# A macaron block with sparse experts on one core: scatter indices, weight reloads, low parts and attention order changed

## The diff under test

- Rows are scattered to the expert buffer with a fixed id in them, so that both copies of a token go out without rewriting columns of the row between them; VectorE works out the output row of each tile's products. The routing weight is multiplied in at the final combination, not in the tile.
- The split gate and up weights are no longer written to DRAM. The raw ones are loaded again ahead of the second loop and split again.
- The low parts of experts 3 to 7 are made between the tiles of the loop; the loop waits for each expert's, not for all.
- The second chunk of the down product and the scores use all 128 partitions (48 and 64 before), with zeros in the added rows.
- 56 matmuls on zeros follow the first loop on TensorE.
- In attention the window selection, the maximum and the split each handle four heads in one instruction; transposes and values run one unit later; the loops over units are unrolled.
- In both fronts hidden steps of the shared MLP move ahead of parts of the routing; the second front's first half of routing and its first hidden steps come earlier.

```diff
-            def load_expert(e):
+            def load_gate_up(e, there):
                 for b, r, n, o in expert_runs(e):
                     src = w_blocks[:, SH_BLOCKS + b, 0:GU].rearrange("p (q n) -> p q n", q=2 * HC)
                     dst = graw[:, e, :].rearrange("p (q n) -> p q n", q=2 * HC)
-                    sp.dma_start(dst[:, :, o:o + n], src[:, :, r:r + n]).then_inc(s_ew[e], 16)
+                    sp.dma_start(dst[:, :, o:o + n], src[:, :, r:r + n]).then_inc(there, 16)
+            def load_expert(e):
+                load_gate_up(e, s_ew[e])
...
-            def store_gate_up():
-                sp.wait_ge(s_eh, E)
-                sp.wait_ge(s_el, E)
-                for w, v in ((0, gul), (1, guh)):
-                    sp.dma_start(gate_up_parts[:, w, :], v[:].bitcast(F32).rearrange("p e n -> p (e n)")).then_inc(s_gs, 16)
...
-                    if f == 0 and s == XG + 2:
-                        store_gate_up()
...
+                for g in range(2):
+                    rows = slice(2 * GR * g, 2 * GR * (g + 1))
+                    sp.dma_start(kring[rows, k, :, g, (P if alone else 0):2 * P].bitcast(F32), keys[rows, :, w].bitcast(F32))\
+                      .then_inc(s_tkeys[k], 16)
...
-            sp.wait_ge(s_gs, 32)
-            fetch_gate_up(0, gul, 0, E)
-            fetch_gate_up(1, guh, 0, EARLY)
-            sp.wait_ge(s_qk[1], UNITS)
-            fetch_gate_up(1, guh, EARLY, E)
+            for e in range(E):
+                load_gate_up(e, s_gr[e])
             routed(1)
...
-            def mark_rows(n, a, t, z):
-                pool.tensor_copy(xa[:, t:z, C_ID].bitcast(I32), iw[:, a, t:z, 0].bitcast(I32))
-                pool.tensor_copy(xa[:, t:z, C_CW], iw[:, a, t:z, 1]).then_inc(s_ids, 1)
-                pool.wait_ge(s_ids, n)
             def scatter_tile(a, t, done):
                 pool.indirect_dma_start(xg_dram, bass.IndirectOffsetOnAxis(ap=idx[:, a, t:t + 1].bitcast(U32), axis=0),
                                         xa[:, t, :], None, bounds_check=EMPTY - 1, oob_is_err=False).then_inc(done, 16)
             def scatter_half(f, h):
-                n = 3 * (2 * f + h)
                 pool.wait_ge(s_slot, 2 * f + h + 1)
-                mark_rows(n + 1, 0, HT * h, HT * (h + 1))
                 for t in range(HT * h, HT * (h + 1)):
                     scatter_tile(0, t, s_sca[t // 2])
-                for b in (2 * h, 2 * h + 1):
-                    pool.wait_ge(s_sca[b], 2 * 16 * (f + 1))
-                    mark_rows(n + 2 + b % 2, 1, 2 * b, 2 * b + 2)
-                    for t in (2 * b, 2 * b + 1):
-                        scatter_tile(1, t, s_scb[b])
+                    scatter_tile(1, t, s_scb[t // 2])
...
+            for g in range(2):
+                other = slice(2 * GR * (1 - g), 2 * GR * (2 - g))
+                pool.memset(kring[other, :, :, g, :].bitcast(F32), 0.0).then_inc(s_krz, 1)
+                pool.wait_ge(s_krz, g + 1)
...
+            def gate_up_high(e):
+                act.wait_ge(s_gr[e], 16 * len(expert_runs(e)))
+                act.activation(guh[:, e, :], graw[:, e, :], ACT.Copy).then_inc(s_eh, 1)
...
+                for c in range(2):
+                    w = dnw[:, bass.ds(e, 1), c, :, :].rearrange("p a w n -> p (a w n)")
                     cs = slice(c * P, (c + 1) * P)
-                    pe.matmul(bank[s % 2], uh[0:rows, s % 2, cs], w, start=c == 0, stop=c == 1, skip_group_check=True)
-                    i = pe.matmul(bank[s % 2][:, 0:H], ul[0:rows, s % 2, cs], w[:, 0:H], start=False, stop=c == 1, skip_group_check=True)
+                    pe.matmul(bank[s % 2], uh[:, s % 2, cs], w, start=c == 0, stop=c == 1, skip_group_check=True)
+                    i = pe.matmul(bank[s % 2][:, 0:H], ul[:, s % 2, cs], w[:, 0:H], start=False, stop=c == 1, skip_group_check=True)
                 i.then_inc(s_dn, 1)
...
-                if f == 0:
-                    pe.wait_ge(s_el, E)
-                else:
-                    pe.wait_ge(s_gr, 3 * 16)
...
+            for n in range(FILL):
+                pe.matmul(bank[7], zeros[:, 0:P], zeros[:], start=True, stop=True)
             pe.wait_ge(s_al, 4)
...
-                    q = qring[rows, r, g // 2, h * P:(h + 1) * P]
+                    q = qring[:, r, g // 2, h * P:(h + 1) * P]
...
                     else:
-                        i = pe.matmul(b[:, lo:lo + 2 * P], q, kring[rows, r, g // 2, :], start=True, stop=True)
-                    if h % 2:
-                        i.then_inc(s_qk[h // 2], 1)
+                        i = pe.matmul(b[:, lo:lo + 2 * P], q, kring[:, r, g // 2, g % 2, :], start=True, stop=True)
+                i.then_inc(s_qk, 1)
...
+                if u >= 2:
+                    turn(u - 2, u % 2, u < 4)
+                if u % 4 == 2 and t >= 0:
+                    turn_sums(t)
+                if u >= 3:
+                    unit_values(u - 3)
+                if u % 4 == 2 and t >= 1:
+                    project(t - 1)
+            def unit_values(u):
+                values(u // 8, u % 4, u % 2, u // 4 % 2, u < 4)
...
+            def gate_up_low(e):
+                dve.wait_ge(s_eh, E + e + 1)
+                dve.tensor_tensor(gul[:, e, :], graw[:, e, :], guh[:, e, :].bitcast(F32), ALU.subtract).then_inc(s_el, 1)
+            def weights_low(f, e):
+                if f == 0:
+                    expert_low(e)
+                else:
+                    gate_up_low(e)
...
-                dve.scalar_tensor_tensor(out=hr[:, s % 2, 0:I_MOE], in0=bank[4 + s % 2][:, I_MOE:EG], scalar=xg[:, s % XG, C_CW:C_CW + 1],
-                                         in1=sg[:, s % 2, :], op0=ALU.mult, op1=ALU.mult).then_inc(s_m, 1)
+                dve.tensor_tensor(hr[:, s % 2, 0:I_MOE], bank[4 + s % 2][:, I_MOE:EG], sg[:, s % 2, :], ALU.mult).then_inc(s_m, 1)
...
+                dve.scalar_tensor_tensor(out=yi[:, s % YR:s % YR + 1], in0=xg[:, s % XG, C_S0:C_S0 + 1], scalar=rowp[:, f, s:s + 1],
+                                         in1=xg[:, s % XG, C_ID:C_ID + 1], op0=ALU.not_equal, op1=ALU.add)
                 dve.tensor_tensor(y[:, s % YR, :], bank[s % 2][:, 0:H], y[:, s % YR, :], ALU.add).then_inc(s_y, 1)
...
+                for a in range(TOPK):
+                    for t in (2 * b, 2 * b + 1):
+                        i = dve.scalar_tensor_tensor(out=x[:, t, :], in0=yab[:, b, t % 2, a, :], scalar=wts[:, a, t:t + 1],
+                                                     in1=x[:, t, :], op0=ALU.mult, op1=ALU.add)
+                    if a == 0:
+                        link(i)
+                i.then_inc(s_fin, 1)
...
             def ffn(f):
-                first = f == 0
-                route_probs(f, 1)
-                route_groups(f, 1)
-                shared_hidden(f, 0)
                 route_experts(f, 1)
+                shared_low(f, 1)
+                shared_hidden(f, 2)
+                route_slots(f, 1)
+                shared_low(f, 2)
+                shared_hidden(f, 3)
+                route_tiles(f)
+                shared_low(f, 3)
+                add_shared(f, 0)
+                route_weights(f, 0)
+                weights_low(f, 0)
+                shared_step(f, 4)
                 route_weights(f, 1)
-                shared_hidden(f, 1)
-                route_slots(f, 1)
-                route_tiles(f)
-                shared_low(f, 0)
-                shared_low(f, 1)
-                shared_step(f, 2)
-                if first:
-                    expert_low(0)
-                shared_step(f, 3)
-                add_shared(f, 0)
-                if first:
-                    expert_low(1)
-                    expert_low(2)
-                shared_step(f, 4)
-                if first:
-                    expert_low(3)
-                    expert_low(4)
+                weights_low(f, 1)
                 shared_step(f, 5)
-                if first:
-                    expert_low(5)
-                    expert_low(6)
-                    expert_low(7)
+                weights_low(f, 2)
                 add_shared(f, 1)
...
+                    if READY + i < E:
+                        weights_low(f, READY + i)
...
-            route_weights(0, 0)
             route_slots(0, 0)
+            shared_hidden(0, 0)
+            route_probs(0, 1)
+            shared_hidden(0, 1)
+            shared_low(0, 0)
+            route_groups(0, 1)
...
                 u, s = 8 * j + k, k % 2
-                for b in range(2):
-                    v = bank[2 * s + b].rearrange("p (h w k) -> p h w k", h=2, w=2)
-                    dve.wait_ge(s_qk[b], u + 1)
-                    dve.memset(idle[:, 2 * s + b:2 * s + b + 1], 0.0)
-                    dve.copy_predicated(v[:, :, 0, :], sel_q[:].bitcast(I32), v[:, :, 1, :]).then_inc(s_sel, 1)
-                for b in range(2):
-                    v = bank[2 * s + b].rearrange("p (h w k) -> p h w k", h=2, w=2)
-                    dve.wait_ge(s_sel, 2 * u + b + 1)
```

(172 more changed lines are left out.)

214 lines of the change are left out of this document (103 added, 111 removed).

## The computation

```python
x = x + 0.5 * ffn(layernorm(x)); x = x + attn(layernorm(x)); x = x + 0.5 * ffn(layernorm(x))

def ffn(x):    # 8 experts of 176 hidden units, 2 per token; a shared MLP of 352 units
    scores = sigmoid(x @ rw.T); sfc = scores + bias
    # best 2 of 4 groups by summed sfc, best 2 experts within them; weights scores/sum*2.5
    routed = sum over experts e of cw[:, e] * ((silu(x @ gw[e].T) * (x @ uw[e].T)) @ dw[e].T)
    return routed + (silu(x @ sgw.T) * (x @ suw.T)) @ sdw.T

def attn(x):   # 16 heads of 16, 4 key/value groups, window of 128
    p = softmax(where(0 <= i - j < 128, q @ k.T / 4, -1e30))
    return (p @ v) @ Wo + bo
```

## Where the time went without the edit

| | |
|---|---|
| time, median of three | 418.98 us |
| profiled execution | 421.75 us, span 419.8 us |
| busy: TensorE (PE) | 325.2 us (77%) |
| busy: VectorE (DVE) | 272.9 us (65%) |
| busy: ScalarE (ACT) | 192.4 us (46%) |
| busy: GpSimd (POOL) | 176.3 us (42%) |
| mean granted TensorE clock | 0.859 of full speed |
| chain that ended last | PE 46%, DVE 30%, issue 11%, DMA 8%, ACT 3% |

### Profiler output for the unedited kernel

The page is one execution under the profiler, slowest core; times in us unless marked ns, Lnnn a source line. Parts: engine busy times, 40 slices in busy tenths (PEclk is TensorE's granted clock), DMA queues, the critical chain, the costliest instruction groups (busy, mean ns, idle before and its releaser), DMA issues.

```text
span 419.8 us, 7135 instructions
## 1 busy us (share of the span) xinstructions
PE 325.2 (77%) x1712; PEld 254.7 (61%) x1712; DVE 272.9 (65%) x817; ACT 192.4 (46%) x626; POOL 176.3 (42%) x294
## 2 busy tenths in 40 slices
PE   5867648980999607989999998888664969999940
PEld 2755637760777406866677776667453967788720
DVE  5887685560366457565988889896867325666625
ACT  2232552650355402665877777664131214555520
POOL 7225670271143402257567666444057401433440
PEclk9598688995599855895999998999958889999985
DMA  7984413189122050233423332653013430333208
GB/s 246 221 201 168 166 67 101 41 333 359 35 80 90 21 200 8 82 88 89 119 62 86 87 87 75 216 246 105 0 55 113 144 98 14 91 105 90 88 15 296
DMA packets 53011, 50.26 MB, mean 120 GB/s; under 512 B 21227, under 2 KB 49263, under 8 KB 52208
## 3 DMA queue, kind: packets, MB, share of 16 engines
q1 hardware_dynamic: 49232, 41.38, 32.2%
q0 software_dynamic: 3744, 8.47, 5.6%
HBM read 24.03 MB, written 19.37 MB: 103 GB/s over the span
## 4 chain that ended last, share of the span: by engine, by line
PE 46%; DVE 30%; issue 11%; DMA 8%; ACT 3%; POOL 1%; DVEq 0%; SPq 0%; POOLq 0%; ACTq 0%
PE psum L915 25%; PE psum L1014 6%; DVE nmax L1501 5%; DMA xg<-xg_dram 3%; DVE pall L1545 3%; PE psum L983 3%; PE psum L1015 2%; PE psum L1002 2%; PE psum L956 2%; DMA yab<-y_dram 2%; DMA y_dram<-y,xg 2%; DVE bst L1225 1%; DVE xa L1244 1%; DVE psum L1497 1%; PE psum L1084 1%
## 5 line engine op out<-in xcount | busy, mean ns | idle before, releaser
L564 POOL DMA_INDIRECT y_dram<-y,xg x46 | 44.9, 976 | 106.7 <-DVE y L1409 104.9
L833 ACT ACTIVATE prob<-psum,nmax 128x128 f32<-128x128 f32 x128 | 45.4, 379 | 2.8 <-DVE nmax L1501 2.8
L1014 PE MATMUL psum<-dnw,uh 128*128 x92 | 46.0, 500 | 0.2
L619 POOL TENSOR_SCALAR_AFFINE_SELECT pcur<-pall 128x512 fp32r<-128x512 f32 x64 | 40.6, 634 | 0.0
L547 POOL DMA_INDIRECT xg_dram<-xa,idx x32 | 33.4, 1044 | 16.3 <-POOL xa L543 9.0
L915 PE MATMUL psum<-guh,th 128*128 x92 | 34.5, 375 | 4.2 <-DVE tl L1392 3.9
L1399 DVE SCALAR_TENSOR_TENSOR hr<-psum,xg,sg 128x176 f32<-128x176 f32 x46 | 18.4, 400 | 26.5 <-ACT sg L713 26.5
L1409 DVE TENSOR_TENSOR y<-psum,y 128x256 f32<-128x256 f32 x46 | 19.5, 425 | 22.4 <-ACT y L728 22.4
L1497 DVE COPY_PREDICATED psum<-sel_q,psum 128x256 f32<-128x256 int32 x64 | 25.8, 442 | 11.0 <-issue 10.6
L845 ACT ACTIVATE pall<-psum 128x256 fp32r<-128x256 f32 x64 | 22.3, 385 | 21.9 <-PE psum L1127 21.0
L915 PE MATMUL psum<-shh,hh 128*128 128x256 f32 x48 | 17.1, 356 | 19.3 <-DVE hl L1371 19.3
(11 more groups left out here) (204 smaller groups left out, 961.2 us busy)
## 6 DMA issues: line engine op xcount, KB each, us to landing
xg<-xg_dram SPq DMA_DIRECT2D x46, 130.0 KB, 2.1
yab<-y_dram SPq DMA_DIRECT2D x8, 512.0 KB, 5.3
qring<-qs SPq DMA_DIRECT2D x64, 64.0 KB, 2.0
gu_dram<-gul SPq DMA_DIRECT2D x1, 2816.0 KB, 10.2
gu_dram<-guh SPq DMA_DIRECT2D x1, 2816.0 KB, 16.8
gul<-gu_dram SPq DMA_DIRECT2D x1, 2816.0 KB, 9.7
xg_dram<-padrow SPq DMA_DIRECT2D x17, 130.0 KB, 2.0
kring<-keys SPq DMA_DIRECT2D x7, 256.0 KB, 2.4
```

What stands on the lines that cost most here:

```text
L564: pool.indirect_dma_start(y_dram, bass.IndirectOffsetOnAxis(ap=xg[:, s % XG, C_ID:C_ID + 1].bitcast(U32), axis=0), y[:, s % YR, :], None, ...
L619: pool.affine_select(out=pcur[:, s, w, :].rearrange("p (h q) -> p h q", h=QG), in_=pall[:, s, w, :].rearrange("p (h q) -> p h q", h=QG), c ...
L833: i = act.activation(prob[:, s, h * P:(h + 1) * P], bank[2 * s + h // 2][:, lo:lo + P], ACT.Exp, bias=nmax[:, s, h:h + 1], accum_out=psums ...
L1014: pe.matmul(bank[s % 2], uh[0:rows, s % 2, cs], w, start=c == 0, stop=c == 1, skip_group_check=True)
```

## Measured

The kernel now needs 8.6% less time.

The changed kernel takes 383.40 us (median of four runs, 381.65 to 393.52) against 419.19 us, a ratio of 0.914 with a 95% interval of 0.9066 to 0.9215: 36 us faster. Runs taken together share a chip and are compared with each other; others are compared by their ratio to the kernel before, too.

A forecast was written before the change was run, and what follows sets the result against it. Stages have different limits: row fetches behind copies, clock, VectorE and then TensorE in attention. 419 - 14 - 8 - 9 - 5 - 4 + 1 = 380, with some overlap 382 us; range 369 to 396, faster 0.96.

The forecast's parts named there:

- minus 14: First expert loop on TensorE, 71.5 us: dropping the copies to DRAM ahead of the row fetches brings it to about 55.
- 2 us for the low parts: First loop: some 2 us lost to five experts' low parts between its first tiles, counted within minus 14.
- keeps its column count and so its time: Down products in the expert loops: same column count, so no change of time from using 128 rows.
- minus 6, and about 2 more: Projections after the first loop: 56 filler matmuls hold the clock, minus 6 us, and about 2 in the first attention units.
- minus 9, TensorE becomes the limit: Attention, 102 us: merged VectorE instructions and the lag save 9 us; TensorE, nearly as full, then limits.
- 0.3 us per unit: Attention: the part counted of some 0.5 us per unit saved on VectorE by merged selections and reductions.
- minus 5 and minus 4: Second front: earlier hidden steps fill the routing wait, despite new casts, minus 5 us; first front: no wait for low parts, minus 4.
- the first front's 4 us: First front: loses the wait for all eight low parts, minus 4 us.
- no change: Second expert loop, 55.0 us in the profile before: forecast change 0, as down products keep their time.
- +1: End of the kernel: the weighted combine adds about 1 us.
- a term of 8 us: Clock term: fillers hold the granted clock, 8 us off projections and first attention units.

## Looking back

### Why the total was right and several terms were not

I forecast 382 us, 369 to 396; it took 383.4. **Three things made the kernel faster**, each shown by undoing it alone: the copies of the split weights to DRAM no longer hold the first loop (put back: 400.46 us, 17.5 more than the changed kernel without its fillers, the 56 matmuls on zeros, took on the same chip; 16 by the ratios to the kernel before, 0.9518 against 0.914), the order of routing and hidden steps in the two fronts (put back: 397.64 us against 383.40, ratio 0.946 against 0.914), and the row count no longer changes inside a tile (48 rows again: 394.96 us against 382.98, 9 us by the ratios, 0.9359 against 0.914). These come to some 38 us by the ratios and 44 by the times where the kernel got 36 us faster; each is uncertain by some 5 us, they may overlap, and other terms gave something back.

- **The first loop, "minus 14": right in cause and nearly in size, but as a balance of terms that I had not seen.** It went from 67.5 us to 56.6 in the profile and 54.7 without fillers. The copies alone are worth 12.6 us of the loop (67.3 with them) and the rows 4.9 (59.6 with 48). I had the copies delay the fetches by standing ahead of them in the queue; put back, they held a scatter of GpSimd's queue as long (9.46 us) as a fetch (8.56 us), with the DMA engines 0.97 busy, so the order in one queue does not explain all of it. What came back: low parts between the tiles hold VectorE (ahead of the loop, the loop takes 51.7 us), and VectorE's new index instruction waits for GpSimd (without GpSimd's subtractions of low parts, 50.2). I had taken 2 us for the low parts; they cost the loop 3.0.
- **The down product, "keeps its column count and so its time": the step that failed.** The matmul on 48 rows behind one on 128 took 0.43 us, on 128 rows 0.23; the transposes of 128 rows behind it went from 0.37 to 0.22. That is 0.35 us per tile at equal columns, and a period of 2.11 instead of 2.46 us. With 128 rows alone the kernel before took 412.06 us (ratio 0.9705), and its second loop 47.0 us instead of 52.0. By durations, 496 ns for the 48-row matmul and 478 for the other, the profile before hid this; the chain of waits and the weight loads showed it, as the first load on each side of the change starts after 0.25 us without one. The Trainium skill's "TensorEngine Tiling (Array Packing)", section Key Properties, says that a change of the tiling mode drains TensorE. The trace fits this if 48 rows count as another mode than 128, which that section does not say; the 0.20 and 0.15 us would then be its size here.
- **The clock, "minus 6, and about 2 more": failed, no gain shown.** The fillers end 9 us before the projections start; the clock is 1.00 with them, 0.76 behind them, and 0.81 in the projections with or without them. Without them the kernel took 382.98 us. In two of six further traces with fillers the projections had 0.92, in the others 0.80 to 0.82; why is open.
- **Attention, "minus 9, TensorE becomes the limit": the size nearly right, the reason not.** Projections and attention fell by 5.0 us in the profile and 7.6 without fillers. Four units take 10.3 to 10.5 us there against 11.5 before. I had counted 0.3 us per unit of VectorE's instruction time; its busy time in attention fell by only 3 us in all, 0.09 per unit (88.8 us before, 85.8 after). What went are waits: of the chain of four units before, 41.7% was "issue", time in which an engine waited for nothing that the profile shows, and without fillers 3%. In one such stretch of 10.47 us the chain there goes through VectorE for 4.4 us, TensorE for 3.8 and ScalarE for 1.9, so no engine alone is the limit; with scores on 64 rows TensorE alone stands in the chain, and four units take 0.36 us more. Merging, lag and unrolling were not undone one by one, so which of them took the waits out is not shown.
- **The fronts, "minus 5 and minus 4": too small, by nearly half.** They fell by 7.7 us each without fillers. I ascribed the first front's 4 us to the dropped wait for all low parts. With the low parts ahead of the loop again, the front ends only 2.4 us later and the loop is 3.0 us shorter, so that is the smaller part and a trade. The order did most of it. With VectorE's routing ahead of the hidden steps, 36 matmuls come behind the routing instead of beside it, 7.1 us at a granted clock of 0.59 instead of 4.4 us at 1.00, and the fronts take 71.0 and 58.2 us, nearly as before (some 1.8 us of the first were lost ahead of the moved steps).
- **The second loop, "no change": 2.1 us shorter in the profile, 3.7 without fillers,** from the rows: on 48 rows again it takes 51.9 us. Some 18 steps had the full period before, which at 0.35 us each would give 6.3; in both traces the loop's chain now has waits for a scatter and the row fetch behind it.
- **The end, "+1":** +0.9 us without fillers, and as much again between the first loop and the projections.

So the total was right in part by luck: a term of 8 us that came to nothing was made up by fronts and rows that I had set too low. The scatter of executions (381 to 394 us) is as large as several of these terms, and the time alone leaves the two small ones (low parts, GpSimd's subtractions) open; for them only stage lengths of single traces speak. What the 64-row scores cost in time, 2 to 5 us by single traces, stays open too.

### What to carry to other kernels

Read TensorE's time from its steps in the chain of waits and the gaps before its weight loads, not from durations: a switch of row count showed there alone. Zero rows that make all matmuls of a loop use 128 partitions can be the cheapest gain. When two engines alternate in a front, move ahead the small steps that release a long run of the other engine, and let the bookkeeping run beside it. Merging instructions may gain more by the waits that go than by their own time, so compare busy time and period before calling an engine the limit. Before adding fillers, look how long the idle time behind them is; before moving work into a loop, see whether its engine has that much slack per turn.

### What was unexpected of the hardware

- A switch from 128 to 48 rows and back costs TensorE 0.20 and 0.15 us per tile here; four scores on 64 rows start 0.67 us ahead of what follows, on 128 rows 0.48.
- A VectorE instruction on 128x1 elements with two operands from SBUF took 1.93 us while GpSimd subtracted from SBUF (1.87 us), and 0.22 us otherwise; one that read PSUM beside SBUF ran in 0.42 us through such a subtraction. The Trainium skill's "SBUF — State Buffer", section Who interferes with whom, has this rule: a VectorE instruction with two SBUF inputs contends with a GpSimd instruction that reads SBUF, and one with at most one SBUF input, outside certain modes, does not; it calls the contention an exclusive lock. The trace agrees in these two cases.
- Two copies of 2816 KB each in the sync engine's queue held a scatter, which GpSimd issues in another queue, for 9.46 us and a fetch in their own queue for 8.56 us, against medians of 2.4 and 2.2 us in the changed kernel.
- The same 36 matmuls took 4.4 us at a granted clock of 1.00 beside the routing, and 7.1 us at 0.59 behind it.
